# Reordering the loads and the first stages of a two-layer decoder kernel: self-attention ahead of the key work

### Which function is being tuned?

```python
x = x + xattn0(layernorm(x), ctx, ...)    # starts with its own norm, causal self-attention, then attends to ctx
x = x + moe0(layernorm(x), ...)           # 8 experts, top 2
x = x + xattn1(layernorm(x), ctx, ctx)    # 16 heads of 8 channels over the 1500 keys
x = x + moe1(layernorm(x), ...)           # 8 experts, top 1
...
def xattn0(xx, ee):
    x = ln(xx, ln1_g, ln1_b)              # the norm of a norm: xx is layernorm(x) already
    x = x + mha(x, x, a1, causal=True)    # 16 heads of 32
    x = ln(x, ln2_g, ln2_b)
    return x + mha(x, ee, a2, causal=False)
def mha(x, y, ...):
    q, k, v = ln(x) @ wq, ln(y) @ wk, ln(y) @ wv
    a = softmax(q @ k.T * D ** -0.5)      # the causal mask multiplies after the softmax
    x_out = x + (a @ v) @ li1_w + li1_b
    return x_out + gelu(ln(x_out) @ li2_w + li2_b) @ li3_w + li3_b
```

### What was edited?

- Loads: the input row block and the two rows of the first norm come in one transfer; the constants in one; then the query and key weights of self-attention, then the context in two parts (112 and 13 partitions), then the value weights and the rest. The one-row vectors come repeated from memory. The part of `YLM` that was filled by a transfer of ones is filled by GpSimd.
- The first two norms become one, with the variance changed so that the result is that of both.
- On TensorE, ScalarE and VectorE the self-attention goes ahead of the `k` jobs, which are spread over the places behind it. ScalarE writes the keys whole into `KL`; GpSimd splits them into `KH` and `KL` after `pool_weights`, in the first cross-attention, instead of VectorE after each job.
- The normalised context is stored once instead of twice side by side, so a `y` job turns each block with two matmuls against the identity, one for each half of the partitions. VectorE scales one batch, GpSimd the other.
- Two of the four fold products (weights of the first cross-attention's queries) come before `ff1` instead of one.

```diff
@@ -143,8 +145,10 @@
 
     BANK = 7
 
-    def __init__(self, K, X, outs=(), affine=None, ready=None):
+    def __init__(self, K, X, outs=(), affine=None, ready=None, twice=False):
         self.K, self.X, self.outs, self.affine, self.ready = K, X, outs, affine, ready
+
+        self.var_of = (1.0 + EPS, EPS * EPS, ALU.mult, ALU.add) if twice else (EPS, None, ALU.add)
         self.var_ready, self.k = K.shared("ln_var_ready", 1)
         self.rstd_ready, _ = K.shared("ln_rstd_ready", 1)
         self.xa_ready, self.xa0 = K.shared("ln_xa_ready", 0 if affine else 1)
@@ -160,7 +164,7 @@
         o.then(nc.vector.bn_stats(K.ln_stats[:, :], self.X))
         o.then(nc.vector.bn_aggr(K.ln_mv[:, :], K.ln_stats[:, :]))
         mean, var = K.ln_mv[:, 0:1], K.ln_mv[:, 1:2]
-        nc.vector.tensor_scalar(K.ln_var[:, :], var, EPS, None, ALU.add).then_inc(self.var_ready, 1)
+        nc.vector.tensor_scalar(K.ln_var[:, :], var, *self.var_of).then_inc(self.var_ready, 1)
         if self.affine:
             dst, gain, bias = self.affine
...
@@ -275,10 +280,13 @@
         self.QS, self.KS, self.YS, self.VS, self.E, self.AT = buffers
         self.MX, self.SM = K.sb("sa_MX", [128, HEADS]), K.sb("sa_SM", [128, HEADS])
 
-    def clear(self, memset, cleared):
-
-        for t in (self.QS, self.YS, self.KS, self.E):
-            memset(t, 0.0).then_inc(cleared, 1)
+    def dve_clear(self, cleared):
+        for t in (self.QS, self.E):
+            self.K.nc.vector.memset(t, 0.0).then_inc(cleared, 1)
+
+    def pool_clear(self, cleared):
+        for t in (self.YS, self.KS):
+            self.K.nc.gpsimd.memset(t, 0.0).then_inc(cleared, 1)
 
     def pe_projections(self, pe):
...
@@ -434,7 +443,7 @@
 
-    BANKS = {"k": (1, 6, 1, 0, 5, 4), "y": (2, 3, 1, 6, 6, 6), "v": (0, 1, 3, 5, 7, 7)}
+    BANKS = {"k": (1, 6, 0, 1, 6, 0), "y": (1, 0, 4, 6, 6, 6), "v": (0, 1, 3, 5, 7, 7)}
     ORDER = "kkkkkkyyyvvyyyvvvv"
...
@@ -489,10 +499,11 @@
                                             self.ctxT[:, at + TT * j:at + TT * j + TT], self.wv1[u],
                                             start=True, stop=True, skip_group_check=True)
             else:
-                pe.wait_ge(self.y_scaled, i // NKC + 1)
+                pe.wait_ge(self.y_scaled[i // NKC], 1)
                 for j in range(4):
-                    last = nc.tensor.transpose(ps[:, bank, TT * j:TT * j + TT], self.K.ytw[:, 4 * i + j, :],
-                                               self.K.ident[0:TT, 0:TT])
+                    for r in (slice(0, 64), slice(64, 128)):
+                        last = nc.tensor.matmul(ps[r, bank, TT * j:TT * j + TT], self.K.ytw[:, 4 * i + j, :],
+                                                self.K.ident[0:TT, 0:TT], start=True, stop=True, skip_group_check=True)
             last.then_inc(self.mm_done, 1)
...
@@ -501,7 +512,7 @@
             bank = self.bank(k)
             act.wait_ge(self.mm_done, k + 1)
             if kind == "k":
-                ins = nc.scalar.activation(K.KH[:, KC * i:KC * i + KC], ps[:, bank, 0:KC], ACT.Identity, bias=self.bk)
+                ins = nc.scalar.activation(K.KL[:, KC * i:KC * i + KC].bitcast(F32), ps[:, bank, 0:KC], ACT.Identity, bias=self.bk)
             elif kind == "v":
...
@@ -516,15 +527,20 @@
             bank = self.bank(k)
             cols = slice(KC * i, KC * i + KC)
             dve.wait_ge(self.high_done, k + 1)
-            if kind == "k":
-                ins = nc.vector.scalar_tensor_tensor(K.KL[:, cols], ps[:, bank, 0:KC], self.bk, K.KH[:, cols].bitcast(F32),
-                                                     ALU.add, ALU.subtract)
-            else:
-                ins = nc.vector.scalar_tensor_tensor(K.YLM[64:128, cols], ps[64:128, bank, 0:KC], self.lny_g[64:128, :],
-                                                     K.YH[64:128, cols].bitcast(F32), ALU.mult, ALU.subtract)
+            ins = nc.vector.scalar_tensor_tensor(K.YLM[64:128, cols], ps[64:128, bank, 0:KC], self.lny_g[64:128, :],
+                                                 K.YH[64:128, cols].bitcast(F32), ALU.mult, ALU.subtract)
             ins.then_inc(self.low_done, 1)
 
+    def pool_split(self, pool, n_keys):
+        nc, K = self.K.nc, self.K
+        pool.wait_ge(self.high_done, n_keys)
+        nc.gpsimd.tensor_copy(K.KH, K.KL.bitcast(F32)).then_inc(self.split_high, 1)
+        pool.wait_ge(self.split_high, 1)
+        nc.gpsimd.tensor_tensor(K.KL, K.KL.bitcast(F32), K.KH.bitcast(F32), ALU.subtract).then_inc(self.split_low, 1)
...
@@ -557,13 +573,17 @@
                                 ALU.pow).then_inc(self.rstd_ready, 1)
 
+    def scale(self, eng, u):
+        rstd = self.batch(self.stat[0:TT, 2, :], u)
+        eng.tensor_tensor(self.batch(self.K.ytw, u), self.batch(self.y, u), along(rstd, CTX_C), ALU.mult).then_inc(self.y_scaled[u], 1)
+
     def dve_scale(self, dve, u):
-        nc, rstd = self.K.nc, self.batch(self.stat[0:TT, 2, :], u)
         dve.wait_ge(self.rstd_ready, u + 1)
-        twice = [TT, NTT, 2, CTX_C]
-        nc.vector.tensor_tensor(self.batch(self.K.ytw, u).rearrange("p n (d c) -> p n d c", d=2),
-                                self.batch(self.y, u).unsqueeze(2).broadcast_to(twice),
-                                rstd.unsqueeze(2).unsqueeze(3).broadcast_to(twice), ALU.mult).then_inc(self.y_scaled, 1)
+        self.scale(self.K.nc.vector, u)
+
+    def pool_scale(self, pool, u):
+        pool.wait_ge(self.rstd_ready, u + 1)
+        self.scale(self.K.nc.gpsimd, u)
...
@@ -1437,38 +1462,29 @@
         @block.sync
         def _(sp):
 
-            sp.dma_start(X0[:, :], d["x"]).then_inc(x_loaded, 16)
-            sp.dma_start(rows[:, 0:2, :], d["rows"][0:2, :].unsqueeze(0).broadcast_to([T, 2, CH])).then_inc(ln1_loaded, 16)
+            sp.dma_start(first_rows[:, :, :], d["x"]).then_inc(x_loaded, 16)
             sp.dma_start(consts[:, :], d["consts"]).then_inc(consts_loaded, 16)
-            sp.dma_start(cols[:, :], d["cols"]).then_inc(consts_loaded, 16)
-            sp.dma_start(ctx, d["ctx"].rearrange("b (r j) c -> r b j c", j=NTT)).then_inc(ctx_loaded, 16)
-            sp.dma_start(a1[:, 0:3 * 512], d["a1"][:, 0:3 * 512]).then_inc(a1_loaded, 16)
+            sp.dma_start(a1[:, 0:2 * 512], d["a1"][:, 0:2 * 512]).then_inc(a1_loaded, 16)
+            keys = d["ctx"].rearrange("b (r j) c -> r b j c", j=NTT)
+            for r in (slice(0, 112), slice(112, TT)):
+                sp.dma_start(ctx[r, :, :], keys[r]).then_inc(ctx_loaded, 16)
+            sp.dma_start(a1[:, 2 * 512:3 * 512], d["a1"][:, 2 * 512:3 * 512]).then_inc(a1v_loaded, 16)
             sp.dma_start(wkv1, d["wkv1"]).then_inc(ctxT_loaded, 16)
             sp.dma_start(ctxT, d["ctxT"]).then_inc(ctxT_loaded, 16)
-            sp.dma_start(rows[:, 2:, :], d["rows"][2:, :].unsqueeze(0).broadcast_to([T, len(ROWS) - 2, CH])
-                         ).then_inc(rows_loaded, 16)
+            sp.dma_start(rows[:, :, :], d["rows"]).then_inc(rows_loaded, 16)
+            sp.dma_start(a1[:, 3 * 512:4 * 512], d["a1"][:, 3 * 512:4 * 512]).then_inc(a1o_loaded, 16)
             sp.dma_start(fold, d["fold"]).then_inc(fold_loaded, 16)
-            sp.dma_start(a1[:, 3 * 512:], d["a1"][:, 3 * 512:]).then_inc(a1b_loaded, 16)
+            sp.dma_start(a1[:, 4 * 512:], d["a1"][:, 4 * 512:]).then_inc(a1b_loaded, 16)
             sp.dma_start(wq1, d["wq1"]).then_inc(l1_loaded, 16)
             sp.dma_start(bq1[:, :], d["bq1"]).then_inc(l1_loaded, 16)
 
-            sp.wait_ge(consts_loaded, 32)
-
-            def ones(n, cols):
-                return K.ones[0:n, 0:TT].unsqueeze(1).broadcast_to([n, cols // TT, TT])
-
-            sp.dma_start(K.YLM[0:64, :].bitcast(F32).rearrange("p (n c) -> p n c", c=TT), ones(64, NB * KEYS)
-                         ).then_inc(ylm_filled, 16)
-
             sp.wait_ge(sa.o_done, NB)
-            sp.wait_ge(bg.y_scaled, NB)
             sp.dma_start(a2, d["a2"]).then_inc(a2_loaded, 16)
...
-            sp.wait_ge(bg.high_done, n_keys)
-            sp.wait_ge(bg.low_done, bg.lows[n_keys])
+            sp.wait_ge(bg.split_low, 1)
             for g in range(4):
                 for term, src in ((1, K.KH), (2, K.KH), (3, K.KL)):
                     sp.dma_start(K.KS[32 * term:32 * term + 32, g, :].bitcast(F32), src[32 * g:32 * g + 32, :].bitcast(F32)
...
@@ -1490,23 +1506,25 @@
             nc.gpsimd.memset(K.minus_half[:, :], -0.5).then_inc(vec_ready, 1)
             nc.gpsimd.memset(K.euler[:, :], math.e).then_inc(vec_ready, 1)
             pool.wait_ge(vec_ready, 2)
-            sa.clear(nc.gpsimd.memset, sa_cleared)
-            ln_in.pool(pool)
+            sa.pool_clear(sa_cleared)
             ln1.pool(pool)
             ln_xy.pool(pool)
             sa.pool(pool, sa_cleared)
             bg.pool_centre(pool)
             nc.gpsimd.memset(K.QM[0:64, :].bitcast(F32), 0.0).then_inc(qm_cleared, 1)
+            nc.gpsimd.memset(K.YLM[0:64, :].bitcast(F32), 1.0).then_inc(ylm_filled, 1)
```

(116 more changed lines are left out.)

### What does the profiler show before the change?

The page is one execution under the profiler, slowest core; times in us unless marked ns, Lnnn a source line. Parts: engine busy times, 40 slices in busy tenths (PEclk is TensorE's granted clock), DMA queues, the critical chain, the costliest instruction groups (busy, mean ns, idle before and its releaser), DMA issues.

```text
span 229.8 us, 4026 instructions; the slowest of 8 cores (224.3 to 229.8 us)
## 1 busy us (share of the span) xinstructions
PE 194.6 (85%) x1579; PEld 139.0 (60%) x1579; DVE 120.6 (52%) x261; ACT 114.2 (50%) x275; POOL 41.2 (18%) x50
## 2 busy tenths in 40 slices
PE   8201997599789999999998689996799999998995
PEld 8101645357567554454453579985556777677995
DVE  2303299945988755665011625334969798124412
ACT  2100478256256664554653335662147776882662
POOL 7101614411220792000000102002300000000200
PEclk9955599959999999999999999999859999999999
DMA  2999952049999199000000000009910000000000
GB/s 28 239 235 344 153 109 53 0 114 287 210 224 212 56 348 340 0 0 3 0 0 3 0 1 3 1 3 331 325 75 0 3 3 0 4 3 0 3 0 10
DMA packets 5112, 21.39 MB, mean 93 GB/s; under 512 B 2201, under 2 KB 2813, under 8 KB 3943
## 3 DMA queue, kind: packets, MB, share of 16 engines
q1 hardware_dynamic: 5095, 21.15, 35.2%
HBM read 15.72 MB, written 0.06 MB: 69 GB/s over the span
## 4 chain that ended last, share of the span: by engine, by line
PE 66%; DVE 14%; DMA 9%; ACT 4%; issue 2%; POOL 2%; SPq 2%; DVEq 0%; ACTq 0%
DMA arena<-in_ctxT 9%; PE ps L964 9%; PE ps L627 8%; PE ps L1230 6%; PE ps L1151 6%; PE ps L957 6%; PE ps L1221 6%; PE ps L1165 5%; PE ps L958 4%; DVE xa_MX L751 4%; PE ps L221 2%; PE ps L850 2%; PE ps L895 2%; PE ps L115 1%; PE ps L246 1%
## 5 line engine op out<-in xcount | busy, mean ns | idle before, releaser
L728 ACT ACTIVATE arena<-ps 125x448 f32<-125x448 f32 x96 | 49.5, 542 | 33.1 <-PE ps L958 22.1
L761 DVE TENSOR_REDUCE xa_MP<-ps 112x1 f32<-112x500 f32 x72 | 45.6, 674 | 16.3 <-PE ps L627 15.7
L179 POOL TENSOR_TENSOR ln_rstd<-ln_var,minus_half 112x1 f32<-112x1 f32 x10 | 5.6, 563 | 121.8 <-DVE ln_var L163 121.8
L1257 ACT ACTIVATE arena<-ps,cols 128x112 f32<-128x112 f32 x64 | 17.2, 359 | 11.8 <-PE ps L1230 11.8
L964 PE MATMUL ps<-arena,ytw 125*64 125x448 f32 x96 | 22.2, 559 | 0.0
L1151 PE MATMUL ps<-Q,KS 128*125 128x224 f32 x96 | 20.6, 305 | 0.3 <-ACT arena L728 0.2
L957 PE MATMUL ps<-Q,YH 128*125 128x448 f32 x48 | 20.6, 429 | 0.2 <-ACT arena L728 0.2
L1151 PEld LDWEIGHTS ps<-Q,KS 128*125 128x125 f32 x96 | 15.4, 192 | 5.4 <-ACT arena L728 3.7
L957 PEld LDWEIGHTS ps<-Q,YH 128*125 128x125 f32 x48 | 8.9, 185 | 15.2 <-ACT arena L728 13.7
L958 PE MATMUL ps<-QM,YLM 128*125 128x448 f32 x48 | 17.6, 367 | 0.0
L1230 PE MATMUL ps<-xnT,W 128*128 128x112 f32 x128 | 16.8, 277 | 0.0
(11 more groups left out here) (163 smaller groups left out, 290.9 us busy)
## 6 DMA issues: line engine op xcount, KB each, us to landing
W<-in_w SPq DMA_DIRECT2D x4, 2048.0 KB
KS<-W SPq DMA_DIRECT2D x12, 375.0 KB, 11.9
arena<-in_a SPq DMA_DIRECT2D x2, 768.0 KB, 23.9
V<-in_fold SPq DMA_DIRECT2D x1, 1280.0 KB, 27.1
arena<-in_a SPq DMA_DIRECT2D x1, 1024.0 KB, 7.2
arena<-in_ctx SPq DMA_DIRECT2D x1, 750.0 KB
arena<-in_ctxT SPq DMA_DIRECT2D x1, 750.0 KB, 21.0
YLM<-consts SPq DMA_DIRECT2D x1, 750.0 KB, 27.2
```

The lines of the kernel that those rows point to most:

```text
L728: nc.scalar.activation(K.PT[:, st % 2, i, :], K.ps[0:TT, self.SCORE_BANKS[n % 2], 0:UC], ACT.Exp, scale=self.scale).then_inc(self.exp_done, 1)
L761: nc.vector.tensor_reduce(K.xa_MP[0:BR, i:i + 1], K.ps[0:BR, self.MAX_BANKS[n % len(self.MAX_BANKS)], 0:KC], axis=AX.X, op=ALU.max).then_i ...
```

### How fast was the old version?

| what | before |
|---|---|
| median time, 3 runs | 230.64 us (229.28 to 231.39) |
| the profiled execution's own time | 231.87 us |
| its span (slowest core; all cores) | 229.8 us (224.3 to 229.8) |
| busy: TensorE / VectorE / ScalarE / GpSimd | 194.6 / 120.6 / 114.2 / 41.2 us |
| DMA rate in the first seven 5.7 us slices | 28, 239, 235, 344, 153, 109, 53 GB/s |
| DMA rate in slices 15 and 16 (weights of the first mixture) | 348, 340 GB/s |
| first transfers, in the order of issue: input, two rows, constants (two), context, q/k/v weights | 56, 112, 239, 54.5, 750, 768 KB |
| TensorE busy from 0 to 22 us | 6.07 us |
| TensorE busy from 72 to 112 us | 40.00 us |

### What was expected?

The kernel was taken to wait for loads until 22 us, then run as one chain to 128 us. The sum was 230.6 - 11 - 2.5 + 0.5 = 217.6 us; predicted 217.5 us, range 212 to 223.5.

### What happened to the run time?

Faster: a run takes 4.6% less time than it did.

| what | before | after |
|---|---|---|
| median time, 4 runs each | 230.62 us | 220.26 us (218.68 to 221.02) |
| ratio after / before, 95% interval | | 0.9544 (0.9494 to 0.9593) |
| profiled execution's time, span of its slowest core | 231.87, 229.8 us | 218.68, 216.6 us |
| mean over the context starts, average of the 8 cores | 18.98 us | 11.79 us |
| first projection starts, average | 20.79 us | 9.75 us |

The change is 10.4 us faster. The shown core of before was its slowest and gains 13.2 us of span; averages over the cores are the fairer comparison, and their spans fall from 226.5 to 215.8 us.

A forecast was written before the change was run, and what follows sets the result against it.

The forecast's parts named there:

- The start of self-attention: Loads at the kernel's start: scores were to start 10 to 12 us earlier, taken as 11 us.
- the key copies: Before the scores: VectorE's key copies still stand behind the mean over the context (1.75 us).
- the bytes ahead of them: Load list: bytes ahead of and with self-attention's weights fall from about 1980 to about 970 KB.
- one common rate: Early loads: at 235 to 239 GB/s the query and key weights should land near 10 us.
- the mean at 11 to 15 us: Before the key copies: the mean over the context was put at 11 to 15 us instead of 20.33.
- The jobs that turn the normalised context: Long attention, TensorE full: doubled turning matmuls use half of its columns each, so counted as even.
- a gain of 2.5 us: Up to the queries: no `ff1` wait for VectorE's low half (0.98 us), one fold product fewer after it; about 2.5 us.
- key jobs between the stages: TensorE between the stages: spread key jobs give back about 0.5 us.
- The split of the keys on GpSimd: GpSimd from near 63 us: 3000 elements per partition twice, some 10 us.
- the later weights: Experts' 4 MB behind the key copies: land near 115 us, ahead of a mixture due near 125.
- The slowing beside VectorE that was feared: Split crawls beside VectorE's reductions, weights slip 25 us, mixture waits 15 us: 233 us; chance of slower 0.04.

### Why the prediction of 217.5 us held in its range, and where it was wrong

The main cause of the gain is that the context is loaded in transfers of 112 and 13 partitions instead of one of 125. Put alone into the kernel before, this edit took the time from 230.6 to 223.4 us, 7.2 of the 10.4 us; undone alone in the changed kernel, it cost 6.8 us (227.0 us). Two transfers of 63 and 62 partitions made it 233.6 us, so the number of partitions decides, not the number of transfers. The mean over the context started on average at 11.8 us with 112 and 13, at 18.7 with 125 and at 25.4 with 63 and 62.

The traces also keep the counts on the semaphore by which a transfer reports that its data land: a transfer of 128 partitions has 16 of them, the context 29 with 112 and 13, 5 with 125, and 11 with 63 and 62, on every core. By the Trainium skill, DMA: Bandwidth & Descriptors, section "Why a DMA increments its semaphore by 16 and not by 1", a transfer runs on the largest number of engines up to 16 that divides its slowest dimension: 16 and 13, 5, and 9 and 2. The trace agrees: 29, 5 and 11 are these sums.

- **The start of self-attention comes about 11 us earlier: the size was right.** The scores moved from 26.55 to 15.06 us on average, 11.5 us. That the key copies would stay behind the mean over the context was right too: with the changed kernel's order but the context in one transfer the projections started at 10.6 us and the scores only at 22.5.
- **The reason given for it was wrong, so the right size was luck.** The prediction took the weights to wait for the bytes ahead of them, 1980 KB before and 970 KB after, at one common rate, and set the mean at 11 to 15 us without a sum; the split of the context has no part in its working. At its rate the 1980 KB would have been in at about 14 us in the kernel before too (an estimate: 8.6 us at 237 GB/s behind a first slice of 5.7 us), but the projections started at 22.0. With the split alone the same bytes stood ahead and the projections started on average at 14.15 us instead of 20.79. The slow transfer had held up everything behind it: in the kernel before eleven of the weights' 16 counts came by 12.7 us and the other five only from 20.1 to 21.95, where with the split alone all came by 14.2; the 1280 KB fold transfer landed 27.1 us after its issue before and 16.0 with the split alone. The changed kernel with the context in one transfer had its scores at 21.9 us on average, 4.6 us earlier than before instead of 11. With the split and the new order of loads together the kernel before took 223.95 us, no better than with the split.
- **The jobs that turn the normalised context were counted as even, since each of the doubled matmuls uses half of TensorE's columns: wrong, and the largest error of the sum.** Two plain matmuls per block took 1.32 us of TensorE per job between its neighbours, where one transpose per block takes 0.58. Three jobs lie in the first cross-attention, where TensorE is full: 3 x 0.74 = 2.2 us. From the queries (12.8 us ahead) to the mixture (10.65 ahead) 2.1 us were lost. With the context stored twice again and one transpose per block this stretch was 83.0 us on average, as in the kernel before, instead of 85.1, and the kernel took 218.4 us.
- **Up to the queries a gain of 2.5 us, of which key jobs between the stages take back 0.5, was expected: 2 us net. About 1.3 came.** On average `ff1` started 11.35 us earlier, the queries 12.8: with one fold product fewer in it, the stretch between them is 1.4 us shorter. The wait of `ff1` for VectorE's low halves is gone, but the time from the scores to `ff1` did not shrink (17.09 us before, 17.23 after). On average the division starts 0.6 us later behind the scores' start (in the shown core it waits 1.09 us for a mask on GpSimd, which stands behind two fills, the `YLM` one of 2.59 us), the output projection 0.5 us later behind the values (a key job stands ahead of it), and in the third norm GpSimd's power takes 1.20 us beside VectorE's scaling instead of 0.56. No run changes these three one by one, so how they share the loss is not shown.
- **The split of the keys on GpSimd and the later weights cost nothing: right.** It took 9.3 us against 10 expected, and the experts' weights landed by 116 us, 11 us before the mixture. The slowing beside VectorE that was feared did not come; VectorE's maxima kept their mean of 674 ns.
- **The order on the engines has its own share.** With one key job put back ahead of the scores the kernel took 222.5 us, 2.2 us more; that job waits for the turned context until 17.6 us, and the scores stand behind it.

In sum, on averages: 11.5 us from the start, 1.3 us up to the queries, 2.1 us lost to the turning jobs, 10.7 us at the mixture, and 10.4 us in the medians.

### What carries over to other kernels?

When loads are late, look at the number of partitions of each transfer before moving it in the list: here one transfer of 125 partitions held up itself and what was issued behind it, and its cut into a multiple of 16 and a rest (112 and 13) took two lines. Moving a load or an instruction forward helps only up to the next wait on the same path; with the context in one transfer the projections ran 12 us ahead of the scores. In a stretch where TensorE is full, count the time from the neighbour before to the neighbour behind an operation, not its columns.

### What did the runs show of the hardware?

- Two transfers of 375 KB or so (63 and 62 partitions) landed 6.8 us later than one of 750 KB, and 13.6 us later than 112 and 13 partitions.
- A transpose of 125 x 128 and two matmuls of 125 x 64 against the identity do the same work; the matmuls show up as four rows per block (16 per job, against 4) and hold TensorE 2.3 times as long (1.32 against 0.58 us).
- GpSimd's power of one column takes 0.55 us alone, 1.20 us beside VectorE's scaling of 0.95 us and 2.00 us beside one of 1.75 us: beside VectorE it ends 0.4 us behind it in both cases. The Trainium skill, Trainium Architecture — The Big Picture, section "What this means for kernel authors", calls the port pair that VectorE and GpSimd share an exclusive lock; the two rows beside VectorE agree. The splitting beside VectorE's maxima showed no such effect on the maxima.
